# The up products and SiLU of a mixture of experts, computed in the routing tail and kept in DRAM

### What is the reference?

```python
def layer(x):                         # x: 8 x 512 tokens of 128 features, f32
    x = x + attention(layernorm(x))   # 16 heads, three kinds of attention, gated and summed
    x = x + experts(layernorm(x))
    return x

def experts(x):                       # 4096 tokens; E = 64 experts of H = 32
    scores = softmax(x @ Wr + br)     # 4096 x 64
    # each expert's scores are sorted over all tokens and summed in groups of 64;
    # the best 64 * 16 of all groups are kept, every other score becomes 0
    fs = grouped_routing_scores(scores)         # and each token's row is divided by its sum
    up   = einsum('td,edh->teh', x, Wup) + bup
    gate = einsum('td,edh->teh', x, Wgate) + bgate
    h = silu(up) * gate * fs[:, :, None]
    return einsum('teh,ehd->td', h, Wdown) + fs @ bdown
```

### What was edited?

Every up product and its SiLU is moved from the expert stage to the routing tail. PE makes all 128 of them there, in four PSUM banks in turn; ACT writes SiLU of each into one of eight slots of a ring in SBUF; SP stores each slot (128 x 512 f32, 256 KB) to a DRAM tensor. The products of the last batch's router stand among the first 13 up products in PE's and ACT's order, and the counting products behind the last. In the expert stage ACT only issues DMAs that load the 128 slots back into the same ring, each as soon as DVE has multiplied the slot's value of eight steps earlier; PE's step keeps the gate, weight and down products, and DVE waits for the load in place of ACT. The normed tokens and the expert weights, all that the up products read, are loaded during the last attention group; the tokens get a buffer of their own, and the last batch's are written there by ACT directly. The selection matrix has a flag of its own and is loaded later.

```diff
@@ -47,6 +47,8 @@
 MASKED = -1e30
 N_P, N_S, N_T = 47, 2, 21
 NARROW = NU // 2
+RING = 8
+UP_BANKS = [0, 1, 2, 5]
 
 PASSES = [(2 << i, (2 << i) >> k) for i in range(9) for k in range(1, i + 2)]
 MERGE = 36
@@ -202,6 +204,7 @@
         runs = [sb(f"runs{i}", [EXPERTS, T]) for i in range(2)]
         x2dram = nc.dram_tensor("x2dram", (B, P, T), F32, kind="Internal").ap()
         score_dram = nc.dram_tensor("score_dram", (B, EXPERTS, T), F32, kind="Internal").ap()
+        silu_dram = nc.dram_tensor("silu_dram", (NBLK, 2 * HT, P, T), F32, kind="Internal").ap()
         sorted_dram = nc.dram_tensor("sorted_dram", (B, EXPERTS, T), F32, kind="Internal").ap()
 
         def span(u):
@@ -253,9 +256,10 @@
         found = sb("found", [P, CAND + 1])
 
 
-        x2nT = flat(pTo[:])
+        x2nT = sb("x2nT", [P, B * T])
+        ring = flat(pTo[:]).rearrange("p (n c) -> p n c", c=T)
         hid = flat(pTe[:]).rearrange("p (n c) -> p n c", c=T)
-        siluT, gateT, hT = hid[:, 0:2], hid[:, 2:4], hid[:, 4:6]
+        gateT, hT = hid[:, 0:2], hid[:, 2:4]
         fblk = [p2T, xnT]
         frest = [p2[:].rearrange("p a b -> p (a b)"), attT[:]]
         fpart = prob[:, 0].rearrange("p a b -> p (a b)").bitcast(BF16)[:, 0:3 * T].rearrange("p (i c) -> p i c", i=3)
@@ -272,7 +276,8 @@
         ident = K("ident")
 
 
-        ld_x, ld_x_others, ld_w, ld_later, ld_e = flag("ld_x"), flag("ld_x_others"), flag("ld_w"), flag("ld_later"), flag("ld_e")
+        ld_x, ld_x_others, ld_w, ld_later, ld_e, ld_sel = (flag("ld_x"), flag("ld_x_others"), flag("ld_w"),
+                                                         flag("ld_later"), flag("ld_e"), flag("ld_sel"))
         cast_done, zero_done = flag("cast_done"), flag("zero_done")
         pe_abs, act_abs, gq_ready = flag("pe_abs"), flag("act_abs"), flag("gq_ready")
 
@@ -324,7 +329,9 @@
                                                    flag("placed", 2 * 6 * 16))
         pe_up, act_up, pe_gt, pe_f, gate_mul, h_ready, pe_dn = (
             flag("pe_up", 2 * HT), flag("act_up", 2 * HT), flag("pe_gt", 2 * HT), flag("pe_f", 2 * HT),
-            flag("gate_mul", 2 * HT, base=1), flag("h_ready", 2 * HT), flag("pe_dn", 2 * HT, base=1))
+            flag("gate_mul", 2 * HT, base=RING + 1), flag("h_ready", 2 * HT), flag("pe_dn", 2 * HT, base=1))
+        silu_kept = [flag(f"silu_kept{i}", 16 * 2 * HT // RING) for i in range(RING)]
+        silu_back = [flag(f"silu_back{i}", 16 * 2 * HT // RING) for i in range(RING)]
         dve_e = flag("dve_e", 4)
         y_scaled, y_ready, stored = flag("y_scaled", 2, base=1), flag("y_ready", 2), flag("stored", 32, base=16)
 
@@ -341,7 +348,7 @@
             (wr[:], w_r), (brb[:], b_r.partition_broadcast(P)), (cbits[:], bits),
             (bup[:], b_up), (bgt[:], b_gt), (bdn[0:EXPERTS, 0, :], b_dn), (bdn[EXPERTS:P, 1, :], b_dn),
         ]
-        loads_experts = [(wup, w_up), (wgt, w_gt), (selw[0:3 * SORT], select),
+        loads_experts = [(wup, w_up), (wgt, w_gt),
                          (wdn.rearrange("p (m c) -> p m c", m=HT), w_dn.rearrange("(m p) c -> p m c", p=P))]
 
         @block.sync
@@ -362,13 +369,29 @@
 
             sp.sem_inc(runs_kept.sem, runs_kept.base)
             sp.sem_inc(score_kept.sem, score_kept.base)
-            with sp.Fori(1, B) as b:
-                tb = b - 1
-                spill(tb)
+            def keep_scores(tb):
                 sp.wait_ge(act_runs.sem, act_runs.at(tb, 1))
                 sp.dma_start(score_dram[tb], probT[:]).then_inc(score_kept.sem, 16)
+
+            def keep_runs(tb):
                 sp.wait_ge(presorted.sem, presorted.at(tb, len(PASSES)))
                 sp.dma_start(sorted_dram[tb], runs[1][:]).then_inc(runs_kept.sem, 16)
+
+            with sp.Fori(1, B - 1) as b:
+                spill(b - 1)
+                keep_scores(b - 1)
+                keep_runs(b - 1)
+            spill(B - 2)
+            keep_scores(B - 2)
+
+
+            sp.wait_ge(act_t2.sem, act_t2.at(B * NG - 1, 1))
+            for dst, src in loads_experts:
+                sp.dma_start(dst, src).then_inc(ld_e.sem, 16)
+            sp.wait_ge(spilled.sem, 16 * (B - 1))
+            sp.dma_start(x2nT[:, 0:(B - 1) * T].rearrange("p (b c) -> p b c", c=T),
+                         x2dram[0:B - 1].rearrange("b p c -> p b c")).then_inc(ld_e.sem, 16)
+            keep_runs(B - 2)
 
             sp.wait_ge(score_kept.sem, 16 * (B - 1) + score_kept.base)
             sp.wait_ge(runs_kept.sem, 16 * (B - 1) + runs_kept.base)
@@ -378,12 +401,13 @@
                     sp.dma_start(dst[half * EXPERTS:(half + 1) * EXPERTS, 0:n * T].rearrange("e (b c) -> e b c", c=T),
                                  kept[half * NBLK:half * NBLK + n].rearrange("b e c -> e b c"))\
                         .then_inc(ld_runs.sem, 16)
-            spill(B - 1)
-            sp.wait_ge(spilled.sem, 16 * B)
-            sp.dma_start(x2nT.rearrange("p (b c) -> p b c", b=B), x2dram.rearrange("b p c -> p b c"))\
-                .then_inc(ld_e.sem, 16)
-            for dst, src in loads_experts:
-                sp.dma_start(dst, src).then_inc(ld_e.sem, 16)
+            sp.dma_start(selw[0:3 * SORT], select).then_inc(ld_sel.sem, 16)
+
+
+            with sp.Fori(0, NBLK) as jj:
+                for n in range(2 * HT):
+                    sp.wait_ge(act_up.sem, act_up.at(jj, n + 1))
+                    sp.dma_start(silu_dram[jj, n], ring[:, n % RING]).then_inc(silu_kept[n % RING].sem, 16)
 
             def place(jj, half):
 
@@ -638,9 +662,9 @@
                 act.activation(attT[:], bank(6), ACT.Copy).then_inc(att_ready.sem, 1)
 
 
-            def x2T_out(tb):
+            def x2T_out(tb, dst=attT[:]):
                 act.wait_ge(pe_x2T.sem, pe_x2T.at(tb, 1))
-                act.activation(attT[:], side, ACT.Copy).then_inc(act_x2T.sem, 1)
+                act.activation(dst, side, ACT.Copy).then_inc(act_x2T.sem, 1)
 
             def runs_out(tb, final=False):
                 act.wait_ge(pe_runs.sem, pe_runs.at(tb, 1))
@@ -750,24 +774,39 @@
             for g in range(NG):
                 group(B - 1, g, False, True)
             att_out(B * NG - 1)
-            x2T_out(B - 1)
-            router_exp(B - 1)
-
-            runs_out(B - 1, True)
+
+            def silu(jj, n):
+
+                slot, m = n % RING, n % HT
+                act.wait_ge(pe_up.sem, pe_up.at(jj, n + 1))
+                if n >= RING:
+                    act.wait_ge(silu_kept[slot].sem, silu_kept[slot].at(jj, 16 * (n // RING)))
+                elif not (isinstance(jj, int) and jj == 0):
+                    act.wait_ge(silu_kept[slot].sem, silu_kept[slot].at(jj, 0))
+                act.activation(ring[:, slot], bank(UP_BANKS[n % 4]), ACT.Silu, bias=bup[:, m:m + 1])\
+                    .then_inc(act_up.sem, 1)
+
+            for n in range(2 * HT):
+                if n == 7:
+                    x2T_out(B - 1, x2nT[:, (B - 1) * T:])
+                if n == 10:
+                    router_exp(B - 1)
+                if n == 13:
+                    runs_out(B - 1, True)
+                silu(0, n)
+            with act.Fori(1, NBLK) as jj:
+                for n in range(2 * HT):
+                    silu(jj, n)
 
             act.wait_ge(above_ready.sem, 1)
             act.activation(sortB, above, ACT.Copy, accum_out=cabove[:]).then_inc(above_counted.sem, 1)
 
+            for slot in range(RING):
+                act.wait_ge(silu_kept[slot].sem, silu_kept[slot].at(NBLK, 0))
             with act.Fori(0, NBLK) as jj:
                 for n in range(2 * HT):
-                    m = n % HT
-                    act.wait_ge(pe_up.sem, pe_up.at(jj, n + 1))
-                    if n >= 2:
-                        act.wait_ge(gate_mul.sem, gate_mul.at(jj, n - 1))
-                    else:
-                        act.wait_ge(gate_mul.sem, gate_mul.at(jj, 0))
-                    act.activation(siluT[:, n % 2], bank(n % 2), ACT.Silu, bias=bup[:, m:m + 1])\
-                        .then_inc(act_up.sem, 1)
+                    act.wait_ge(gate_mul.sem, gate_mul.at(jj, n + 1 - RING))
+                    act.dma_start(ring[:, n % RING], silu_dram[jj, n]).then_inc(silu_back[n % RING].sem, 16)
 
         @block.tensor
         def _(pe):
@@ -971,10 +1010,10 @@
                     mm = pe.transpose(side[:, tile(t)], xn[:, t], ident)
                 mm.then_inc(pe_x2T.sem, 1)
 
-            def router_in(tb):
+            def router_in(tb, tokens=attT):
                 pe.wait_ge(act_x2T.sem, act_x2T.at(tb, 1))
                 for t in range(TT):
-                    mm = pe.matmul(side[:, t * EXPERTS:(t + 1) * EXPERTS], attT[:, tile(t)], wr[:],
+                    mm = pe.matmul(side[:, t * EXPERTS:(t + 1) * EXPERTS], tokens[:, tile(t)], wr[:],
                                    start=True, stop=True)
                 mm.then_inc(pe_lg.sem, 1)
 
@@ -1196,9 +1235,28 @@
             turn(it, NU - 1)
             weigh_values(it, NG - 1, TT - 1)
             project(it, NG - 1)
```

(45 more changed lines are left out.)

### What did one profiled run look like?

The page is one execution under the profiler, slowest core; times in us unless marked ns, Lnnn a source line. Parts: engine busy times, 40 slices in busy tenths (PEclk is TensorE's granted clock), DMA queues, the critical chain, the costliest instruction groups (busy, mean ns, idle before and its releaser), DMA issues.

```text
span 2490.8 us, 47441 instructions
## 1 busy us (share of the span) xinstructions
PE 2184.3 (88%) x16176; PEld 1470.7 (59%) x16176; DVE 1938.4 (78%) x4182; ACT 1108.8 (45%) x3106; POOL 903.2 (36%) x753
## 2 busy tenths in 40 slices
PE   4899999999999999999999999999997003999999
PEld 3566666666666666666666666666664002666665
DVE  4578779978987898789879978988887997555554
ACT  2455555555555555555455545555553000222222
POOL 1354444444544454444444444545453000000000
PEclk9899999999999999999999999999998555999999
DMA  3000000000000000000000000000001200000000
GB/s 103 1 2 1 2 8 2 1 4 8 2 1 4 8 2 3 6 4 1 4 8 1 1 4 8 2 1 4 8 2 38 90 0 4 11 8 12 10 9 9
DMA packets 17821, 24.50 MB, mean 10 GB/s; under 512 B 4336, under 2 KB 11248, under 8 KB 17328
## 3 DMA queue, kind: packets, MB, share of 16 engines
q1 hardware_dynamic: 17584, 21.48, 3.1%
HBM read 13.87 MB, written 6.03 MB: 8 GB/s over the span
## 4 chain that ended last, share of the span: by engine, by line
PE 58%; DVE 27%; issue 10%; POOL 2%; ACT 2%; DVEq 0%; DMA 0%; SPq 0%; POOLq 0%; ACTq 0%
PE banks L920 14%; PE banks L936 8%; PE banks L953 5%; PE banks L1248 4%; PE banks L1225 4%; PE banks L1227 4%; PE banks L838 3%; DVE nmax L1425 3%; DVE pTe L1444 3%; PE banks L842 2%; DVE pTo L1444 2%; POOL prob L424 2%; PE banks L849 2%; DVE qT L1800 2%; DVE qT L1801 1%
## 5 line engine op out<-in xcount | busy, mean ns | idle before, releaser
L424 POOL TENSOR_TENSOR prob<-prob,rec 128x768 f32<-128x768 f32 (+3 forms) x480 | 621.5, 1295 | 550.7 <-DVE rec L1434 550.6
L630 ACT ACTIVATE prob<-banks,nmax 128x384 f32<-128x384 f32 (+3 forms) x960 | 507.2, 535 | 429.0 <-DVE nmax L1425 427.3
L1425 DVE TENSOR_REDUCE nmax<-banks 128x2 f32<-128x768 f32 (+3 forms) x512 | 417.3, 815 | 99.3 <-PE banks L922 97.8
L936 PEld LDWEIGHTS banks<-cst,prob 128*128 128x128 f32 x2496 | 286.9, 143 | 186.0 <-issue 109.5
L936 PE MATMUL banks<-cst,prob 128*128 128x128 f32 x2496 | 361.3, 277 | 37.5 <-DVE pTe L1444 16.9
L920 PE MATMUL banks<-k3T,qT 128*128 128x128 f32 (+3 forms) x1024 | 390.1, 463 | 0.0
L920 PE MATMUL banks<-k1T,qT 128*128 128x128 f32 (+3 forms) x1024 | 372.8, 446 | 16.3 <-issue 16.1
L1444 DVE COPY pTo<-banks 128x512 f32<-128x512 f32 (+1 forms) x256 | 243.4, 951 | 73.4 <-PE banks L936 71.9
L430 POOL TENSOR_TENSOR qk<-ra,rb 128x512 f32<-128x512 f32 x128 | 173.7, 1357 | 277.6 <-DVE rb L1310 277.6
L922 PE MATMUL banks<-maskb,identb 128*128 128x128 bf16 x1024 | 225.1, 220 | 0.0
L769 ACT ACTIVATE pTe<-banks,bup 128x512 f32<-128x512 f32 x128 | 88.0, 687 | 298.9 <-PE banks L1225 298.9
(11 more groups left out here) (256 smaller groups left out, 3566.9 us busy)
## 6 DMA issues: line engine op xcount, KB each, us to landing
x2dram<-attT SPq DMA_DIRECT2D x8, 256.0 KB, 2.0
pTo<-x2dram SPq DMA_DIRECT2D x1, 2048.0 KB, 9.6
prob<-prob SPq DMA_DIRECT2D x48, 32.0 KB, 1.8
wide<-in_w_up SPq DMA_DIRECT2D x1, 1024.0 KB, 11.6
wide<-in_w_gt SPq DMA_DIRECT2D x1, 1024.0 KB, 13.5
out_x<-xn SPq DMA_DIRECT2D x4, 256.0 KB, 2.3
out_x<-sq SPq DMA_DIRECT2D x4, 256.0 KB, 2.3
score_dram<-probT SPq DMA_DIRECT2D x7, 128.0 KB, 2.3
```

The costliest lines, as they stand in the source:

```text
L424: pool.tensor_tensor(p, p, rec[:, u % 2].unsqueeze(2).to_broadcast([P, 2, span(u)]), ALU.mult)\
L630: ins = act.activation(probs(u)[:, a], score_tiles(u)[:, a], ACT.Exp, bias=nmax[:, u % 2, a:a + 1], accum_out=den[:, u % 2, a:a + 1])
L936: mm = pe.transpose(turn_tiles(u)[:, a, tile(kb)], probs(u)[:, a, tile(kb)], ident)
L1425: dve.tensor_reduce(nmax[:, u % 2], score_tiles(u), AX.X, ALU.max, negate=True).then_inc(maxed.sem, 1)
```

### How long did it take before?

| | us |
|---|---|
| time, median of 3 executions | 2495.28 |
| lowest and highest of the 3 | 2491.68, 2496.5 |
| span of the profiled execution | 2490.8 |
| PE busy in it | 2184.3 (88%) |
| DVE busy | 1938.4 (78%) |
| ACT busy | 1108.8 (45%) |
| POOL busy | 903.2 (36%) |
| DMA: moved in all | 24.50 MB, 10 GB/s |

### Faster or slower?

Change in run time: -3.9%.

| | before | after |
|---|---|---|
| time, median, us | 2494.84 | 2395.86 |
| lowest to highest, us | 2491.68 to 2496.5 | 2394.39 to 2397.41 |
| span of the profiled execution, us | 2490.8 | 2395.2 |
| PE busy, us | 2184.3 | 2188.5 |
| mean granted clock of PE | 0.947 | 0.966 |

The ratio is 0.9607, 95% interval 0.9594 to 0.9621: 99.0 us less by the medians. PE's busy time is nearly the same (2184.3 and 2188.5 us), so work was moved and not removed.

A forecast was written before the change was run, and what follows sets the result against it. The prediction took TensorE to bound the expert stage: 2495.3 us, less 110 for the moved up products, plus 6 for VectorE falling behind and 9 for late counts, gave 2400 us, range 2375 to 2440.

The forecast's parts named there:

- a step of 1.96 us: Expert stage: without the 0.86 us up product, TensorE's step falls from 2.82 us to 1.96 us.
- 110 us less 6 us in the stage: Expert stage: 128 up products of 0.86 us leave, 110 us; 6 us taken off for VectorE behind at splits and scaling.
- The loads back: Expert stage: loading back needs 256 KB per 1.96 us, 134 GB/s, with some 287 GB/s to be had.
- The work fits in the tail: Routing tail: about 135 us of TensorE room holds 110 us of products and 117 us of stores, if nothing waits.
- one after another at 2.0 us each: Routing tail: serial stores take 256 us, counts start some 121 us late, total 2512 us; slower by over 0.2%: 0.06.
- The tail longer by 9 us: Routing tail: counts 9 us late, behind all 128 up products, the first dozen held up by the last router.
- The alternating tables: Routing tail: exp and SiLU alternate tables, named among the reasons for counts 9 us late; no size of its own.
- -110 + 6 + 9: Whole kernel: 2495.3 us less 110 for up products, plus 6 for VectorE and 9 for late counts, 2400 us.

### Why was the prediction right?

**What bounded the stage, and what its step became.** The prediction said that TensorE sets the pace of the expert stage, that the up product is 0.86 us of a step of 2.82, and that a step of 1.96 us would be left. The step is 1.97 us. This is the main cause of the result: 128 up products left a stage in which PE was busy without a gap, and went to the routing tail, where PE had stood idle for 117 us (from 1931 to 2049 us) and ACT for nearly as long. The stage became 104.3 us shorter. That nothing else in the change brought this is shown by the kernel before with its up products left out and nothing put in their place: its stage lasted 279.96 us, against 279.26 in the changed kernel and 383.59 before.

**110 us less 6 us in the stage.** The sum was right, 104 us. The 6 us were a judgement: VectorE was to be behind in the steps where it splits weights and at each half's scaling. The stage came out 5.7 us short of the 110. These two places cost 3.5 of them, the scaling 2.6 and the splits 0.9. The other 2.0 were not foreseen: 1.1 came with a low clock that lasted longer, and 0.9 is the first up product. That the size is so near to 6 is in part luck.

The first up product lay ahead of the stage in the kernel before: it began at 2090.02 us, and PE then waited 13.43 us for the placed weights, so to take it out shortened nothing there. With it 127 up products and not 128 left the stage.

The clock: PE comes to the stage at a granted clock of 0.5, after a wait of 13.43 us before and 16.25 us in the changed kernel, and stays there longer. The first fast gate or up product begins 7.45 us after the stage's first weights product before, and 7.69 us after it in the changed kernel, though an up product has gone from between them. At the 0.86 us that the sum takes for each it should have been 6.59: 1.1 us lost. PE before and after (L1231 and L1286 are the weights product, L1225 the up product, L1227 and L1282 the gate product, L1303 the down products):

```profile
2090.02 2.06 PE L1225 MATMUL banks<-pTo,wide 128*128 128x512 f32 x2
...
2107.21 0.61 PE L1231 MATMUL banks<-prob,wide 96*128 96x512 bf16 x1 [13.43 <-DMA prob<-prob]
2107.72 2.07 PE L1225 MATMUL banks<-pTo,wide 128*128 x2
2109.58 1.91 PE L1227 MATMUL banks<-pTo,wide 128*128 x2
...
2112.79 1.14 PE L1244 MATMUL banks<-bdn,p2T 128*128 128x128 f32 x8
...
2114.66 1.02 PE L1225 MATMUL banks<-pTo,wide 128*128 x2
```

```profile
2115.94 0.61 PE L1286 MATMUL banks<-prob,wide 96*128 96x512 bf16 x1 [16.25 <-DMA prob<-prob]
2116.34 2.07 PE L1282 MATMUL banks<-x2nT,wide 128*128 x2
2118.21 0.63 PE L1286 MATMUL banks<-prob,wide 96*128 96x512 bf16 x1
...
2120.20 2.06 PE L1299 MATMUL banks<-bdn,p2T 128*128 128x128 f32 x8
2122.05 1.75 PE L1303 MATMUL banks<-wide,pTe 128*128 128x128 f32 x8
2123.63 1.02 PE L1282 MATMUL banks<-x2nT,wide 128*128 x2
```

The granted clock rose from 0.5 to 1.00 at about 2112.3 us before and 2123.5 after: the eight bias products of 1.14 us before (L1244) took 2.06 (L1299). There is only one profile of the kernel before, and no run isolated this cost, so its cause is not shown. The Trainium skill, page "TensorE: Matmul & The Clock Gate", Part 1, says that the number of products that run cold at a kernel's start varies between runs of the same kernel. In the traces here the five kernels without up products in the stage agree with one another (their bias products took 2.05 or 2.06 us in all five) and differ from the kernel before.

The scaling, at the turn from one half to the next: PE must wait there until VectorE has read the finished half from its bank. VectorE is not behind in its work there, as it waits 1.61 us for PE's last down product before it begins. But the end of that read lies at 2158.4 us before, when PE was still busy with the products of the next step, and at 2154.6 after, when it had run out of them. PE before, and then the changed kernel:

```profile
2158.82 0.38 PE L1231 MATMUL banks<-prob,wide 96*128 96x512 bf16 x1
...
2160.83 1.06 PE L1248 MATMUL banks<-wide,pTe 128*128 128x128 f32 x8
```

```profile
2153.95 0.69 DVE L1827 TENSOR_TENSOR xn<-banks,yrec 128x512 f32<-128x512 f32 x1
```

```profile
2154.21 0.38 PE L1286 MATMUL banks<-prob,wide 96*128 96x512 bf16 x1
2154.70 1.05 PE L1296 MATMUL banks<-cst,xnT 128*128 128x1 f32 x8
...
2156.59 1.06 PE L1303 MATMUL banks<-wide,pTe 128*128 128x128 f32 x8
```

From the weights product to the down products it is 2.38 us (2156.59 - 2154.21), before 2.01 (2160.83 - 2158.82): 0.37 in each of seven turns, 2.6 us.

The splits: in most steps with a split VectorE keeps up and PE's step stays at 1.97 us, but seven of the 128 steps are longer: three last 2.11 us, three 2.02 and one 2.29, 0.9 us in all. One of them, where a part of the split (L1796) delays VectorE's products and the down products have to wait for the second of these (L1816):

```profile
2199.92 0.69 DVE L1796 TENSOR_TENSOR attT<-p,prob 64x512 f32<-64x512 f32 x1
...
2201.05 1.02 PE L1282 MATMUL banks<-x2nT,wide 128*128 x2
2201.43 0.69 DVE L1816 TENSOR_TENSOR pTe<-pTe,banks 128x512 f32<-128x512 f32 x1
...
2202.17 1.16 PE L1303 MATMUL banks<-wide,pTe 128*128 128x128 f32 x8
...
2203.17 1.02 PE L1282 MATMUL banks<-x2nT,wide 128*128 x2
```

Together these are 5.5 of the 5.7 us by which 104.3 falls short of 110; the 0.2 left are within the rounding of the 0.86. The kernel before without its up products has nearly the same shortfall (103.6 us gained) and lengthens at the same turns and splits, so it belongs to the shorter step and not to the loads.

**The loads back are nearly free.** The prediction put nothing for them, as 134 GB/s were wanted and some 287 to be had. The 287 was too low, as the stores alone ran at 305 GB/s with a DMA share of 0.81, but that changed nothing here. With the loads left out the changed kernel took 2397.3 us, against 2395.9, so no gain in time shows. In the traces only the first placement of the routing weights came 1.1 us earlier.

**The work fits in the tail.** The prediction gave TensorE 135 us of room for 110 us of products and 117 us of stores. The last up product ended at 2037.5 us and the first counting product began at 2056.4. The stores did not go one after another at 2.0 us each, the way by which the kernel would have been slower: they overlapped, one every 0.86 us, at 305 GB/s and a DMA share of 0.81.

**The tail longer by 9 us: the size right, the reason half wrong.** It was 8.0. The prediction held the counting products to be late because they stand behind 128 products in TensorE's order. They waited 18.96 us for VectorE, so that the two sizes agree is luck.

What was late was the last router. Its exp stood on ScalarE behind two SiLUs whose ring slots were not yet stored, since the stores stood behind the loads of 1.8 MB of scores and runs that come back for the sort: the first was issued 2.9 us after its SiLU and took 9.8 us to land, where 2.1 is usual. That took the sort's start from 16.9 to 23.6 us after attention's end. The prediction had the router holding up the up products, by 15 to 20 us; it did, by some 10 (they took 120.4 us from the first to the end of the last, for 110 us of work), but this cost nothing. What cost time is that the SiLUs held up the router. Of the 8.0 us, 6.7 arose there.

With the router's exp and copies moved ahead of those SiLUs the kernel took 2388.5 us, 7.3 less, and the sort began at 15.3 us. With only the stores put ahead of those loads it began at 19.1. Another 1.1 us came from the loads back: with them left out, the first counting product and the first weights product were 58.36 us apart, as before (58.41), and 59.50 with them. The alternating tables, which the prediction named, were a part: one load of 1.28 us stands ahead of exp and one behind it. The Trainium skill, page "ScalarE: Activation LUTs", section "What ACT_TABLE_LOAD costs", gives about 2.66 us for a switch, of which 1283 ns are the load and the rest a drain. The trace agrees with the load but shows no drain: the SiLUs end at 1932.96 us and exp starts at 1934.27, 1.31 us later.

**The sum.** -110 + 6 + 9 had 2400 us as its result; counted from attention's last add the profiles give -110 + 5.7 + 8.0 = -96.3, and the medians -99.0. The 2.7 us between them are within what varies between executions: attention's last add began between 1915.2 and 1920.5 us in six profiles, with nearly the same work ahead of it, and the profiled execution of the changed kernel was the slowest of its four (2397.41 us).

### What carries over to other kernels?

Work that depends on nothing late can be moved from a stage that one engine bounds to a stretch where that engine idles, and a round trip through DRAM was a cheap way to keep it here, with loads up to seven steps ahead (other depths were not tried). Expect its full duration as the gain, less what the moved work had covered (here waits at loop turns and behind VectorE's other work, 3.5 us of 110, and perhaps slow-clock time) and less what had run inside a wait. In the stretch that takes the work, look for the short chain that was critical there, and put it ahead of the moved work in every queue it shares: the engine's own order and the DMA queue's, as a buffer that waits for its store makes one depend on the other.

### What did the hardware show that was not expected?

The moved products helped the chain beside them. With PE kept busy by up products, the last router's transposes took 0.66 us in place of 1.12 and its logits 1.09 in place of 1.97: the granted clock from 1922 to 1930 us was 1.00, and 0.50 in the kernel before, where PE stood idle between these products. These 1.3 us are most of the 1.6 by which the kernel with the router moved ahead starts its sort earlier, after attention's last add, than the kernel before (15.3 us against 16.9). Storing at 305 GB/s and running ACT at 80% of the time beside it slowed DVE's sort hardly at all: from the sort's start to the first counting product it is 115.6 us against 115.3.
